# Two head groups' products with V in one PSUM bank, 16 rows apart

### Which function is being tuned?

```python
q, k, v = (split(q), split(k), split(v))          # (b, 16, t, 8)
q = apply_rope(q)
k = apply_rope(k)
att = jnp.einsum('bhqd,bhkd->bhqk', q, k) / scale
att = jnp.where(mask[None, None, :, :], att, -jnp.inf)
att = jax.nn.softmax(att, axis=-1)
y = jnp.einsum('bhqk,bhkd->bhqd', att, v)
y = y.transpose(0, 2, 1, 3).reshape(b, t, d)
y = y @ Wo.T + bo
```

### What was edited?

Two head groups share one bank. The slot of 32 weight columns in V now holds zeros in columns 0 to 15, V in 16 to 23 and the ones in 24. For an odd group the 32-column window begins at the slot's start, so its results land in rows 16 to 24 of the quadrant. For an even group it begins 16 columns further, so V comes first and the window ends with the next slot's zeros; its results land in rows 0 to 8. Both groups accumulate in the same bank: only the even one starts it and only the odd one stops it. So there are two copies to Y, two normalisations and two out-projection products per batch for four. The denominators leave from eight rows 16 apart and come back in eight copies for four. The bank assignments and the order of the steps are changed with it: the value bank is kept from an even group to the copy after the odd one, the value products stand at steps 7, 9 and 15 (behind the step's last maximum jobs at 7 and 15) and 2, and several other steps move.

```diff
+TWOS = GROUPS // 2
+VC = 32
+VO = VC // 2
-VALUE_STEPS = (7, 10, 14)
+VALUE_STEPS = (7, 9, 15)
...
-        wo = sb("wo", [P, GROUPS, P])
+        wo = sb("wo", [P, TWOS, P])
-        V = sb("V", [P, 2, QT * H, 32])
+        V = sb("V", [P, 2 * QT * H * VC + VO])
+        V4 = V[:, 0:2 * QT * H * VC].rearrange("p (a n c) -> p a n c", a=2, c=VC)
...
-        PROJ_BANK, X_BANK, V_BANK, H2_BANK, ROUTE_BANK, OUT_BANK, ATT_BANK = (1, 1, 0, 0), 1, 0, 1, 1, 0, 0
-        PV_BANK, MAX_BANK = (1, 0, 1, 0), (1, 0)
+        PROJ_BANK, X_BANK, V_BANK, H2_BANK, ROUTE_BANK, OUT_BANK, ATT_BANK = (0, 0, 1, 0), 0, 0, 0, 0, 1, 1
+        PV_BANK, MAX_BANK = 1, (0, 1)
-        den_scr = nc.dram_tensor("den_scr", [4, GROUPS, T], F32).ap()
-        rden_scr = nc.dram_tensor("rden_scr", [4, GROUPS, T], F32).ap()
+        den_scr = nc.dram_tensor("den_scr", [8, TWOS, T], F32).ap()
+        rden_scr = nc.dram_tensor("rden_scr", [8, TWOS, T], F32).ap()
...
-                wait("Y_sb", 4 * sl + 2)
-                sp.dma_start(den_scr, Y[HD:P:32, par, :, :]).then_inc(s["den_out"], 16)
+                wait("Y_sb", 2 * sl + 1)
+                sp.dma_start(den_scr, Y[HD:P:VO, par, 0:TWOS, :]).then_inc(s["den_out"], 16)
...
-                for q in range(4):
-                    sp.dma_start(RB[32 * q:32 * q + HD, :, :], rden_scr[q].partition_broadcast(HD))\
+                for k in range(8):
+                    sp.dma_start(RB[VO * k:VO * k + HD, 0:TWOS, :], rden_scr[k].partition_broadcast(HD))\
                         .then_inc(s["rb_in"], 16)
...
-            wo_v = d["woT"].rearrange("(g q f) o -> q f g o", g=GROUPS, q=4)
+            wo_v = d["woT"].rearrange("(w g q f) o -> q g f w o", w=TWOS, g=2, q=4)
             for q in range(4):
-                sp.dma_start(wo[32 * q:32 * q + HD, :, :], wo_v[q]).then_inc(s["wo_in"], 16)
+                for g in range(2):
+                    sp.dma_start(wo[VC * q + VO * g:VC * q + VO * g + HD, :, :], wo_v[q, g]).then_inc(s["wo_in"], 16)
...
-                misc = take_bank(PV_BANK[g], "Y_sb", 4 * b + g + 3)
+                if g % 2 == 0:
+                    take_bank(PV_BANK, "Y_sb", 2 * b + g // 2 + 2)
+                misc = MISC[PV_BANK]
                 for kt in range(QT):
                     for q in range(4):
                         h = 4 * g + q
-                        mm = pe.matmul(misc[32 * q:32 * q + 32, P * kt:T], V[:, par, kt * H + h, :],
+                        at = VC * ((par * QT + kt) * H + h) + (VO if g % 2 == 0 else 0)
+                        mm = pe.matmul(misc[32 * q:32 * q + 32, P * kt:T], V[:, at:at + VC],
                                        PT[:, (h // 2) % 4, h % 2, KT_COL[kt]:KT_COL[kt] + KT_N[kt]],
-                                       start=(kt == 0), stop=(kt == QT - 1))
+                                       start=(kt == 0 and g % 2 == 0), stop=(kt == QT - 1 and g % 2 == 1))
...
-                for g in range(GROUPS):
-                    mm = pe.matmul(misc, wo[:, g, :], Y[:, ypar, g, :], start=(g == 0), stop=(g == GROUPS - 1))
+                for w in range(TWOS):
+                    mm = pe.matmul(misc, wo[:, w, :], Y[:, ypar, w, :], start=(w == 0), stop=(w == TWOS - 1))
...
-            pe.sem_inc(s["pv_ps"], 1)
+            pe.wait_ge(s["cleared"], NCLEAR)
+            pe.matmul(MISC[PV_BANK], cf["ident"], PT[:, 2, 0, 0:T], start=True, stop=False).then_inc(s["pv_ps"], 1)
...
                     if t == 0:
                         project_v(i, par)
-                    if a and t == 1:
-                        turn_x(i + 2)
                     if t == 2:
                         values(i - 1, 1 - par, 3)
+                    if a and t == 2:
+                        turn_x(i + 2)
...
-                    if t in VALUE_STEPS:
-                        values(i, par, VALUE_STEPS.index(t))
                     if t == 9:
+                        values(i, par, 1)
+                    if t == 10:
                         turn_h2(i)
-                    if t == 11:
-                        route(i)
                     if t == 12:
                         project_out(i, 1 - par)
-                    if m and t == 12:
-                        turn_max(i + 1, 0)
                     if t == 13:
                         turn_att(i)
                     if maxima:
                         max_scores(*behind, slice(2, None))
+                    if t == 7:
+                        values(i, par, 0)
+                    if t == 11:
+                        route(i)
+                    if m and t == 12:
+                        turn_max(i + 1, 0)
+                    if t == 15:
+                        values(i, par, 2)
...
-            def values(b, par, g):
-                act.wait_ge(s["pv_ps"], GROUPS * b + g + 3)
-                act.activation(Y[:, par, g, :].rearrange("p (a t q) -> p a q t", a=QT, t=2),
-                               MISC[PV_BANK[g]].rearrange("p (a q t) -> p a q t", a=QT, t=2), ACT.Copy).then_inc(s["Y_sb"], 1)
+            def values(b, par, w):
+                act.wait_ge(s["pv_ps"], GROUPS * b + 2 * w + 4)
+                act.activation(Y[:, par, w, :].rearrange("p (a t q) -> p a q t", a=QT, t=2),
+                               MISC[PV_BANK].rearrange("p (a q t) -> p a q t", a=QT, t=2), ACT.Copy).then_inc(s["Y_sb"], 1)
...
                     exps(i, t)
-                    if a and t == 1:
+                    if t == 2:
+                        values(i - 1, 1 - par, 1)
+                    if a and t == 2:
                         turn_x(i + 2, par)
-                    if t == 2:
-                        values(i - 1, 1 - par, 3)
...
-                    if t in VALUE_STEPS:
-                        values(i, par, VALUE_STEPS.index(t))
-                    if t == 9:
+                    if t == 10:
                         turn_h2(i)
+                        values(i, par, 0)
...
-                    if t in (8, 9):
-                        for g in (2 * t - 16, 2 * t - 15):
-                            normalise(i, 1 - par, g)
+                    if t == 9:
+                        for w in range(TWOS):
+                            normalise(i, 1 - par, w)
...
-                dve.tensor_tensor(yn_last[:, a, :].rearrange("p (h f) -> p h f", h=H), turned[:, :, 0:HD],
-                                  inverse.unsqueeze(2).to_broadcast([P, H, HD]), ALU.mult).then_inc(s["ynlast_sb"], 1)
+                for w in range(TWOS):
+                    ins = dve.tensor_tensor(yn_last[:, a, D // 2 * w:D // 2 * w + D // 2].rearrange("p (g q f) -> p g q f", g=2, q=4),
+                                            turned[:, w, :, :, 0:HD], inverse[:, w].unsqueeze(3).to_broadcast([P, 2, 4, HD]), ALU.mult)
+                ins.then_inc(s["ynlast_sb"], 1)
```

More of the change, by code:

```diff
@@ L175, in adaln_moe_block @@
         G2 = PTf[:, 8804:8804 + CH + 2].bitcast(BF16).rearrange("p (a n) -> p a n", a=2)
-        Vf = V[:, :, :, :].rearrange("p a n c -> p (a n c)")
+        Vf = V
         w1 = Vf[:, 0:2 * FF].rearrange("p (a n) -> p a n", a=2)
@@ L394, in _ @@
             body(7, 1, a=False, m=False)
-            wait("Y_sb", GROUPS * NB + 2)
+            wait("Y_sb", TWOS * NB + 1)
             def load_expert(e, par):
@@ L614, in _ @@
                 pe.wait_ge(*held[k])
-            pe.wait_ge(s["wo_in"], 80)
-            pe.sem_inc(s["pv_ps"], 1)
+            pe.wait_ge(s["wo_in"], 144)
+            pe.wait_ge(s["cleared"], NCLEAR)
+            pe.matmul(MISC[PV_BANK], cf["ident"], PT[:, 2, 0, 0:T], start=True, stop=False).then_inc(s["pv_ps"], 1)
             pe.sem_inc(s["score_ps"], 1)
             def body(i, par, a=True, m=True):
-                held[ATT_BANK], held[PV_BANK[2]] = (s["x2_sb"], i + 1), (s["Y_sb"], GROUPS * i + 1)
+                held[MAX_BANK[0]], held[PV_BANK] = (s["mrow_sb"], 2 * i + 1), (s["Y_sb"], TWOS * i + 1)
                 for t in range(H):
@@ L658, in _ @@
             pe.wait_ge(s["job_free"], NJ * NB + MAX_BANKS)
-            for g in range(GROUPS - 1):
-                turn_y(g, range(3))
+            turn_y(0, range(3))
             values(7, 1, 3)
             pe.wait_ge(s["score_free"], NX * NB + 1)
-            for g in range(GROUPS - 1):
-                turn_y(g, (3,))
-            turn_y(GROUPS - 1, range(4))
+            turn_y(0, (3,))
+            turn_y(1, range(4))
             turn_h2(8)
@@ L828, in _ @@
                 act.dma_start(qk_scr[0, 1, 1, first:first + n].rearrange("s r t -> r s t"), parts[64:P, 1, 0:n, :]).then_inc(s["parts_out"], 16)
-            act.activation(V[:, :, :, :].rearrange("p a n c -> p (a n c)"), cst[:, TABLES:TABLES + 1].to_broadcast([P, 4 * QT * H * 16]),
+            act.activation(V[:, :], cst[:, TABLES:TABLES + 1].to_broadcast([P, 2 * QT * H * VC + VO]),
                            ACT.Copy, scale=0.0).then_inc(s["V_zero"], 1)
@@ L869, in _ @@
             body(7, 1, a=False, m=False)
-            values(7, 1, 3)
+            values(7, 1, 1)
             turn_h2(8)
```

(20 more changed lines are left out.)

7 lines of the change are left out of this document (3 added, 4 removed).

### What does the profiler show before the change?

How to read it: one execution, slowest core, us unless ns; L and a number is a source line. 1 busy time by engine, 2 the same in 40 slices (tenths; PEclk the granted TensorE clock), 3 DMA queues, 4 the chain that set the end, 5 groups by cost and what they waited for, 6 DMA issues and landing times.

```text
span 667.3 us, 12490 instructions
## 1 busy us (share of the span) xinstructions
PE 485.2 (73%) x3564; PEld 284.4 (43%) x3564; DVE 428.8 (64%) x1238; ACT 288.8 (43%) x510; POOL 393.7 (59%) x518
## 2 busy tenths in 40 slices
PE   4568998998989989999989886310037998897300
PEld 2224555555544554555545443200015776666300
DVE  4768758858778588587756502687785565441187
ACT  1511666756665666666665763110003223232022
POOL 3835294575764846658635564395035777777464
PEclk9957999999999999999989997555557999898855
DMA  8455225326145252351440092401001233231544
GB/s 226 97 120 124 70 46 123 70 53 160 20 96 134 47 133 50 69 145 24 108 117 3 25 263 72 134 0 8 0 18 38 82 85 112 72 93 49 165 123 126
DMA packets 91506, 58.33 MB, mean 87 GB/s; under 512 B 38160, under 2 KB 86416, under 8 KB 91152
## 3 DMA queue, kind: packets, MB, share of 16 engines
q1 hardware_dynamic: 87968, 51.04, 30.8%
q0 software_dynamic: 3072, 6.49, 3.4%
q10 hardware_dynamic: 432, 0.39, 0.3%
HBM read 31.91 MB, written 25.99 MB: 87 GB/s over the span
## 4 chain that ended last, share of the span: by engine, by line
PE 34%; DVE 18%; POOL 15%; issue 11%; DMA 10%; SPq 6%; ACT 5%; DVEq 0%; POOLq 0%; ACTq 0%
PE S L529 7%; PE S L484 5%; PE S L538 4%; POOL Y L968 4%; PE S L731 4%; PE S L504 4%; ACT PT L787 3%; DVE nmx L1230 3%; DMA den_scr<-Y 2%; DVE rope L1417 2%; POOL PT L962 2%; PE S L722 2%; POOL PT L1101 2%; PE S L463 2%; POOL acc_scr L1109 2%
## 5 line engine op out<-in xcount | busy, mean ns | idle before, releaser
L1230 DVE TENSOR_REDUCE nmx<-S 128x1 f32<-128x448 f32 (+6 forms) x352 | 190.1, 585 | 88.1 <-PE S L486 86.0
L787 ACT ACTIVATE PT<-S 128x512 f32<-128x512 f32 x320 | 169.0, 597 | 38.0 <-PE S L504 37.9
L962 POOL TENSOR_SCALAR_AFFINE_SELECT PT<-PT 128x256 f32<-128x256 f32 x256 | 97.3, 429 | 82.4 <-ACT PT L787 82.4
L484 PE MATMUL S<-Kt,Qt 96*128 96x512 bf16 (+7 forms) x512 | 114.0, 301 | 16.3 <-DVE nmx L1230 12.3
L504 PE MATMUL S<-Qt,Kt 98*128 98x512 bf16 (+3 forms) x512 | 95.8, 304 | 15.6 <-ACT PT L787 12.0
L529 PE MATMUL S<-PT,V 128*32 128x512 f32 (+3 forms) x1056 | 80.0, 445 | 4.0 <-POOL PT L962 4.0
L1101 POOL DMA_INDIRECT PT<-h_scr,Qt x48 | 50.8, 1058 | 51.7 <-issue 45.3
L486 PE MATMUL S<-masks 128*128 128x64 bf16 (+2 forms) x352 | 74.3, 213 | 0.0
L484 PEld LDWEIGHTS S<-Kt,Qt 96*128 96x128 bf16 x512 | 43.8, 102 | 60.3 <-DVE nmx L1230 32.4
L504 PEld LDWEIGHTS S<-Qt,Kt 98*128 98x128 bf16 x512 | 41.2, 98 | 55.7 <-ACT PT L787 23.5
L1109 POOL DMA_INDIRECT acc_scr<-PT,Qt x48 | 49.1, 1024 | 19.4 <-issue 13.4
(11 more groups left out here) (204 smaller groups left out, 711.7 us busy)
## 6 DMA issues: line engine op xcount, KB each, us to landing
Qt<-qk_scr SPq DMA_DIRECT2D x32, 192.0 KB, 3.5
Kt<-qk_scr SPq DMA_DIRECT2D x32, 192.0 KB, 3.6
qk_scr<-parts SPq DMA_DIRECT2D x31, 192.0 KB, 2.8
acc_scr<-zrow SPq DMA_DIRECT2D x2, 2048.0 KB, 12.7
V<-in_w SPq DMA_DIRECT2D x16, 256.0 KB, 3.3
qk_scr<-parts SPq DMA_DIRECT2D x31, 128.0 KB, 2.8
h_scr<-h SPq DMA_DIRECT2D x9, 256.0 KB, 2.9
X<-in_x SPq DMA_DIRECT2D x8, 256.0 KB, 4.4
```

Source lines behind the costliest of these rows:

```text
L484: pe.matmul(bank[:, e * w:e * w + w], queries, Kt[0:TROWS, par, j, 0:w], start=(e == 0), stop=False)
L787: act.activation(o, bank if k < 2 else bank.rearrange("p (h n) -> p h n", h=2), ACT.Exp, scale=SCALE)\
L962: pool.affine_select(out=block[:, :, t, :], in_=block[:, :, t, :], compare_op=ALU.is_ge, fill=0.0, base=QH * t, pattern=[[0, 4], [1, QH]], ...
L1230: dve.tensor_reduce(nmx[:, hf, t % 2, first:first + pairs, t // 2], S[:, EXP_BANKS + n % MAX_BANKS, 0:pairs * w].rearrange("p (e n) -> p e ...
```

### How fast was the old version?

| what | value |
|---|---|
| median of three runs | 668.89 us |
| the profiled execution's own time | 669.07 us |
| its span, first to last instruction | 667.3 us |
| mean granted TensorE clock | 0.866 of full speed |
| TensorE matmul busy | 485.2 us (73%) |
| VectorE busy | 428.8 us (64%) |
| GpSimd busy | 393.7 us (59%) |
| ScalarE busy | 288.8 us (43%) |

### What did the forecast say?

TensorE was taken to set the pace in the six loop bodies. Gains of 6 x 3.0 + 2.3 + 4.8 - 0.2 = 24.9 us against 669.07 gave 644, rounded to 645, range 637 to 658.

### Faster or slower?

Run time went down by 2.9%.

The kernel after takes 650.63 us (median of 4 runs, 648.83 to 652.75) against 668.5 us of the kernel before: a ratio of 0.9705, 95% interval 0.9669 to 0.9741. The forecast, 645 with a range of 637 to 658, had the sign and, within its range, the size, but not each step. The profiled execution of after took 648.83 us, so 20.24 us less than that of before (669.07), where the sum of the forecast has 24.9. It is the fastest of its four runs; the medians differ by 17.9 us.

A forecast was written before the change was run, and what follows sets the result against it.

The forecast's parts named there:

- Part 1: Out-projection on TensorE: four matmuls remain of eight, -1.76 us per body; shifted value products priced at 0.
- Part 2: End of the body: third value product moves from step 14 to the end of step 15, costing 0.3 us.
- Part 3: Waits in the rest of the loop body: 1.6 us per body gained in sum.
- (a): Body's start: VectorE ends its normalisations about 0.9 us earlier, so 0.4 us of TensorE's waits come back.
- (b): Next input's transposes move from step 1 behind step 2's value product: 0.1 us lost, bounds 0 and 0.9.
- (c): Denominators on SyncE leave near 8.9 us into the body, 1.35 us earlier: 1.1 us of waits gained.
- (d): Step 7's first value product, behind the last maximum job, shares its bank with the third projection: 0.4 us lost.
- (e): GpSimd does two normalisations for four, so ScalarE's 2.57 us wait goes: 0.6 us left over at 183.53.
- Part 4: Denominators' return in eight 32 KB copies for four of 64 KB: same 6.0 us landing, 1.8 us slack.
- Rival B: Reciprocals' copies cost by number and land 6 us later: slower, about 677 us; chance 0.05.
- rival C: Gaps shrink so the clock also holds around batch 6 and the last value product: about 637 us; chance 0.08.
- rival A: Waits only move, another late releaser behind each; loop bodies gain 1.5 us each, about 655.5 us; chance 0.25.

The follow-up runs named there:

- doubling: The changed kernel with its two out-projection products of every batch done twice over: 666.73 us, ratio 0.9938 to the kernel before.
- the second profile: The changed kernel with GpSimd's modulation meant to wait for VectorE's normalisation, but the count was one too low and always met: 653.04 us, 0.9733 to the kernel before.
- the kernel with two edits: The changed kernel with the next input's normalisation behind the maxima of step 1 and the denominators issued ahead of the fills: 645.72 us, 0.9643 to the kernel before.

### Why was the prediction right, and where not?

- **Part 1** (-1.76 per body): right. 1.79 us are left of 3.52 in body 2, and doubling cost 1.72 in body 0. The value products stayed at 2.36 us where the clock held, and those at 4.05 do not speak for a dearer product: in the kernel before with half the projection one takes 4.46 us (370.85) at a granted clock of 0.52; a shifted window and two groups in one bank cost nothing that shows.
- **Part 2** (+0.3): mis-sized, +0.7 (9.02 for 8.30). The terms were there, but the waits for the reductions came as 0.58 and 0.16 behind one of 0.39 for ScalarE at 185.01, which I had not counted. The ScalarE wait at the body's start did go.
- **Part 3** (-1.6): the term that failed. The projection came 0.6 us earlier into body 2. (a) Of the 0.4 at the start, none in that body: moving the product put the modulation beside the normalisation, a collision that I had not looked for, and VectorE needs 2.43 us for 1.59; by the 42.03 and 42.06 of the run with the denominators first, against 40.94, the normalisation in this place costs 1.1 per body. (b) and (f) show no wait. (c) The modulation ended at 3.69 as forecast (3.6), but the denominators left at 9.48, not 8.9: the copy of Y that they come from, which I had left out, ended at 9.21. The 1.11 us wait went to 0.48, not to 0; bodies 1 to 3 are 0.4 to 0.8 us over that run's 42.03. (d) cost 0.23 for 0.4. (e) No wait is left where 183.53 had its, but that wait was 0.35 us, so the 0.6 was too much by its own row. Without the two losses the projection starts 30.12 us into body 2 (176.34, scores at 146.22) and Part 3 gives 2.45, though with two edits that the change does not have: the direction of its reasoning was good, two covers were missing.
- **Part 4**: the copies of RB landed sooner, not later: in batch 6, 4.4 us from the first issue to the first use behind a wait (333.05 to 337.43), for 6.1 in batch 6 of the kernel before (345.81 to 351.89) and 6.0 in the earlier trace rows. Rival B falls. I had read the Trainium skill, page "DMA: Bandwidth & Descriptors", section "Measured (HBM→SBUF, 128 partitions, SWDGE, issued from GpSimd)", as a cost per copy, from copies that GpSimd issues; the 4.4 us of these copies, which SyncE issues, speak against that reading.
- **Batches 6 and 7.** Batch 6 gave 4.27 for 2.3, at a clock of 1.00 for 0.96 and with the 2.00 us wait for Kt gone; but body 5, at 43.73 with its slow product, had paid: the two together give 4.18 for the 5.3 forecast. In the second profile, where body 5 has no slow product (41.08), the wait for Kt is there with 1.53 us and the two together give 3.54. Batch 7 gave 3.14 for 4.8: from its start to the projection 24.73 for 24.25, because the product at 369.00 took 1.69 us too long, without which the 1.27 us wait's going would be seen (the kernel with two edits, whose product there is at the full rate, takes 23.09); from there to the last product 10.35 for 13.97, 3.6 as forecast (1.77 + 1.8).
- **The clock.** The last value product at the full rate gave 2.14 us that I had left out (in rival C's case). The start and the end gave 0.74 and 1.14, counted at 0 and as a loss of 0.2; I did not look for their cause. Part 5's identity matmul and copies at least cost nothing that shows.
- **Rivals.** The loop body gained 1.47 in the mean, the 1.5 of rival A, but not for its reason: neither the inputs' DMA chain at step 3 nor the reductions of step 7 is waited for in the loop of after. Its total of 655.5 is 5 too high because of the clock and the last batches.
- **The signs listed.** 32 matmuls at L546 and no wait for ScalarE at the body's start came as listed; the wait that answers to 168.27 is shorter, not gone; the wait at step 15 is 0.58 us, not one to two; GpSimd waits for RB over 1 us once, 1.36 in batch 6; the bodies, at 42.42, lie nearer to rival A's 42.9 than to 41.3.

The total came out near partly by luck, because a miss of 9.2 us in the bodies and 1.7 in batch 7 met gains of 2.0 in batch 6 and of 4.2 (0.74 + 2.14 + 1.34) that were not in the sum: 24.9 - 9.2 - 1.7 + 6.2 = 20.2.

### What carries over to other kernels?

When an edit moves a step, look at what then runs beside it on every other engine, not only at what waits for it: an instruction priced alone (1.09 us for four) may cost twice that in its new place, and half as much again in its old one. Two waits in series hide each other, so an edit that gains nothing alone may be half of one that does: look at what else holds the same transfer, and try the edits together before either is dropped. Price work removed from the pacing engine from its rows and believe it; treat each freed wait as likely to come back at the next late release.

### What was not expected of the hardware?

VectorE's four normalisations took 1.09 to 1.11 us alone, 1.57 to 1.59 with GpSimd's masks beside them and 2.31 to 2.43 with its modulation. Eight copies of 32 KB into RB came sooner to their use than four of 64 KB, 4.4 for 6.1 us in batch 6. Value products of 32 matmuls took 2.36 us or about 4.05; in the windows of after the granted clock is 1.00 (2.4 GHz) from 360.14 to 362.44 and 0.57, near the lower level of 1.2 GHz, from 369.00 to 373.00:

```profile
360.14:362.44 2.30, 2.30 (x35) 0.94 (x33) 1.21 (x3) 0.43 (x1) 0.00 (x0) 1.00 0.39 114
366.77:369.00 2.23, 1.89 (x9) 0.53 (x9) 0.55 (x1) 2.23 (x5) 1.42 (x4) 1.00 0.14 31
369.00:373.00 4.00, 4.00 (x34) 1.42 (x34) 0.00 (x0) 1.05 (x3) 2.82 (x8) 0.57 0.26 74
```

TensorE had waited twice for ScalarE just ahead of 369.00 (0.63 and 0.32 us), and twice for VectorE ahead of 314.19 (0.58 and 0.17), but bodies 1 to 4 have the same small waits with no slow product behind them, and in the second profile of this kernel it is body 4 that has one. Why the one falls and the other does not, no run here settles; the kernel with the two waits removed has none in its bodies, at 362.21 in its batch 7 the product takes 2.36, and there the projection falls instead (3.42 us for four matmuls).
